# Reordering TensorE's queue in a post-norm decoder layer: score halves, context values and banks

### What is the reference?

```python
Q, K, V = (jnp.einsum('btd,hkd->bthk', x, W) + b for W, b in ((W_Q, b_Q), (W_K, b_K), (W_V, b_V)))
attn = softmax(jnp.einsum('bqhk,bshk->bhqs', Q, K) / sqrt(64))
x = layernorm(x + jnp.einsum('bqhk,hdk->bqd', jnp.einsum('bhqs,bshk->bqhk', attn, V), W_O) + b_O)
q, k, v = ((z @ W.T + b).reshape(16, 128, 16, 64) for z, W, b in ((x, Wq, bq), (ctx, Wk, bk), (ctx, Wv, bv)))
attn = softmax(jnp.einsum('bshd,bsgd->bshg', q, k) / sqrt(64))
out = jnp.einsum('bshg,bsgd->bshd', attn, v).transpose(0, 2, 1, 3).reshape(16, -1, 1024)
x = layernorm(x + out @ Wo.T + bo)
x = layernorm(x + light_out + heavy_out)     # two feed-forward branches, every row is routed
```

### What was edited?

In TensorE's queue the first score half moves up behind the weighted values, ahead of the output projection. The context values move from ahead of the output projection to behind it and the transposes of p2, and the second score half follows them. The two weighted cross sums now stand together ahead of both halves of the cross queries. The first two transposes of p move from the start of a step to the end of the one before, and in the first step block E is projected whole. The transposes of x1 and of x2 go to score banks, the cross queries to banks 2 and 3, the weighted cross sums to 4 and 5. The queues of VectorE, ScalarE and GpSimd are reordered to match. No product, eviction or transfer is added or taken away.

```diff
 
-        V2, O, PT2, X1T, PV2, Q2, O2, S2 = [2, 3], 4, 5, 2, [3, 4], [5, 2], 3, 4
-        BLOCK_BANKS = {"A": [3, 5, 4, 2], "B": [2, 3, 4, 5], "C": [2, 3, 4, 5], "D": [2, 3, 4, 5],
-                       "E": [2, 3, 4, 5], "F": [2, 3, 4, 5]}
+        V2, O, PT2, PV2, Q2, O2, S2 = [2, 3], 4, 5, [4, 5], [2, 3], 2, 4
+        X1T, X2T, X2T_IN_LAST_STEP = 7, 0, 6
+        BLOCK_BANKS = {blk: [2, 3, 4, 5] for blk in "ABCDEF"}
         FIRST_BANKS = S_BANK
...
@@ -306,8 +306,7 @@
                     if d:
 
                         sp.wait_ge(mm_pv2, 2 * s - 2)
-                    else:
-                        sp.wait_ge(v2s_ready, 2 * s)
+                    sp.wait_ge(v2s_ready, 2 * s)
                     for pp in range(2):
                         for j in range(J):
                             for ih in range(IH):
...
+                if d:
+                    over_sum2(s)
                 if a:
 
                     pool.wait_ge(in_xres[par], 16 * (h + 1))
                     nc.gpsimd.tensor_tensor(xres[par][:], xres[par][:], bo_row[:], ALU.add).then_inc(xres_ready, 1)
-                if d:
-                    over_sum2(s)
                 if bc:
                     pool.wait_ge(mv1_ready, s)
...
                     qk_out(0, "B")
                 if static and s == LAST - 1:
                     f_high(0)
-                if bc:
-                    transposed(0)
-                    transposed(1)
+                projecting = phase < 2 and a
+                if bc:
+                    transposed(2)
+                    transposed(3)
                 if phase == 0 and a and bc:
                     qk_out(g, "B")
                 if phase == 1 and a:
                     if static:
                         act.wait_ge(in_bqk2, 32)
                     k2_out(g, "E")
+                if d and projecting:
+                    exp2(s)
                 if phase == 0 and a:
                     qk_out(g, "C")
                 if static and s == 0:
                     split_hi(4)
                     split_hi(5)
-                if bc:
-                    transposed(2)
-                    transposed(3)
-                if d:
-                    exp2(s)
                 if phase == 0 and a:
                     qk_out(g, "D")
                 if phase == 1 and a:
...
                     c_high(0)
                     split_hi(6)
                     split_hi(7)
+                if d and not projecting:
+                    exp2(s)
                 if not static or s > 2:
                     normed_x2(s - 1)
-                    x2_transposed(s - 1, V_BANK[0])
                 if a:
                     exponentials(0)
-                if phase == 0 and bc and a:
-
-                    act.wait_ge(mm_v2, 2 * s)
-                    c_high(g)
+                    exponentials(1)
                 if static and s == LAST - 1:
                     act.wait_ge(in_ffn, 8 * 16)
...
@@ -560,8 +556,14 @@
                 if bc:
                     act.wait_ge(mm_x1t, s)
                     nc.scalar.activation(x1t[:], bank(X1T, T), ACT.Copy).then_inc(x1t_ready, 1)
+                if not static or s > 2:
+                    x2_transposed(s - 1, X2T if a else X2T_IN_LAST_STEP)
                 if a:
-                    exponentials(1)
+                    exponentials(2)
+                if phase == 0 and bc and a:
+
+                    act.wait_ge(mm_v2, 2 * s)
+                    c_high(g)
                 if phase == 3 and not static:
 
                     act.wait_ge(mm_v, 2 * s + 2)
@@ -573,8 +575,9 @@
                         gelu(0, c)
                     f_high(1)
                 if a:
-                    exponentials(2)
                     exponentials(3)
+                    transposed(0)
+                    transposed(1)
                 if phase == 3 and not static:
                     qk_out(g + 1, "A")
...
 
+                def inverse_sums(half):
+                    heads = slice(8 * half, 8 * half + 8)
+                    dve.wait_ge(exp_ready, 4 * s + 2 * half + 2)
+                    nc.vector.reciprocal(row_inv[:, heads], row_sum[:, heads]).then_inc(inv_ready, 1)
+
+                def values2_out(u):
+                    if u == 0 and static and s == 1:
+                        dve.wait_ge(in_bv2, 16)
+                    if u == 0 and d:
+
+                        dve.wait_ge(v2_moved, 16 * 16 * (s - 1))
+                    dve.wait_ge(mm_v2, 2 * s - 2 + u + 1)
+                    nc.vector.tensor_tensor(v2s[:, u * BANK:(u + 1) * BANK], bank(V2[u]),
+                                            bv2_row[:, u * BANK:(u + 1) * BANK], ALU.add).then_inc(v2s_ready, 1)
+
                 if static and s == 0:
                     x_low(0)
...
                 if static and s == 0:
                     split_lo(4)
                     split_lo(5)
-                if d:
+                projecting = phase < 2 and a
+                if d and projecting:
                     sums2(s)
                 if phase == 0 and a:
...
@@ -744,15 +763,12 @@
                                                 bank(PV_BANK[u]).rearrange("p (c t) -> p c t", c=4),
                                                 bv[:, 4 * u:4 * u + 4].unsqueeze(2).to_broadcast([128, 4, T]),
                                                 ALU.add).then_inc(ot_ready, 1)
-                    if static and s == 1:
-                        dve.wait_ge(in_bv2, 16)
-                    if d:
-
-                        dve.wait_ge(v2_moved, 16 * 16 * (s - 1))
-                    for u in range(2):
-                        dve.wait_ge(mm_v2, 2 * s - 2 + u + 1)
-                        nc.vector.tensor_tensor(v2s[:, u * BANK:(u + 1) * BANK], bank(V2[u]),
-                                                bv2_row[:, u * BANK:(u + 1) * BANK], ALU.add).then_inc(v2s_ready, 1)
+                        if u == 0 and d and not projecting:
+                            sums2(s)
+                if a:
+                    score_max(0)
+                    score_max(1)
+                if bc:
                     dve.wait_ge(mm_o, s)
                     dve.wait_ge(xres_ready, s)
                     nc.vector.tensor_tensor(t1[:], bank(O, D), xres[b_par][:], ALU.add).then_inc(sum1_ready, 1)
@@ -766,15 +782,15 @@
                     if static and s == 2:
                         dve.wait_ge(in_mask, 16)
                     block_diagonal(s, 0)
-                if a:
-                    score_max(0)
+                    block_diagonal(s, 1)
                 if bc:
                     dve.wait_ge(rs1_ready, s)
                     nc.vector.tensor_scalar(x1[:], t1[:], mv1[:, 0:1], rs1[:, 0:1], ALU.subtract, ALU.mult).then_inc(x1_ready, 1)
                 if a:
-                    score_max(1)
-                if d:
-                    block_diagonal(s, 1)
+                    inverse_sums(0)
+                if bc:
+                    values2_out(0)
+                    values2_out(1)
                 if a:
                     score_max(2)
...
@@ -789,9 +805,6 @@
                     q2_out(0)
                 if d:
                     regrouped(s)
-                if a:
-                    dve.wait_ge(exp_ready, 4 * s + 2)
-                    nc.vector.reciprocal(row_inv[:, 0:8], row_sum[:, 0:8]).then_inc(inv_ready, 1)
                 if bc:
                     q2_out(1)
                 if phase == 0 and a and bc:
@@ -799,8 +812,7 @@
                 if phase == 3 and not static:
                     qk_out(g + 1, "A")
                 if a:
-                    dve.wait_ge(exp_ready, 4 * s + 4)
-                    nc.vector.reciprocal(row_inv[:, 8:16], row_sum[:, 8:16]).then_inc(inv_ready, 1)
+                    inverse_sums(1)
                 if d:
                     stats2(s, par)
...
@@ -928,7 +940,7 @@
 
             def weighted_v2(s, ih):
 
-                pe.wait_ge(pb_ready, 2 * (s - 2) + ih + 1)
+                pe.wait_ge(pb_ready, 2 * (s - 2) + 2)
                 for n in range(2 * J):
                     j, pp = n // 2, n % 2
...
                     elif phase == 1 and a:
                         read_k2(r, "F")
-                    elif r == 1 and late:
+                    elif r == 0 and late:
 
...
+                def scores(half):
+                    for i in range(8):
+                        hd = 8 * half + i
+                        rows = slice(64 * (i % 2), 64 * (i % 2) + 64)
+                        cols = slice(((hd // 2) * GB + phase) * T, ((hd // 2) * GB + phase + 1) * T)
+                        mm = nc.tensor.matmul(bank(S_BANK[2 * half + i % 2])[:, (i // 2) * T:(i // 2 + 1) * T],
+                                              qt[rows, cols], kt[rows, cols], start=True, stop=True)
+                        if i >= 6:
+                            mm.then_inc(mm_s, 1)
+
+                def project_q2(u):
+
+                    pe.wait_ge(v2s_ready, 2 * s - 2 + u + 1)
```

(208 more changed lines are left out.)

### What does the profiler show before the change?

How to read it: one execution, slowest core, us unless ns; L and a number is a source line. 1 busy time by engine, 2 the same in 40 slices (tenths; PEclk the granted TensorE clock), 3 DMA queues, 4 the chain that set the end, 5 groups by cost and what they waited for, 6 DMA issues and landing times.

```text
span 449.7 us, 14957 instructions
## 1 busy us (share of the span) xinstructions
PE 405.2 (90%) x6068; PEld 350.8 (78%) x6068; DVE 292.0 (65%) x655; ACT 243.2 (54%) x828; POOL 146.4 (33%) x218
## 2 busy tenths in 40 slices
PE   8879799999899999998999989998999999898793
PEld 7668678788788788787888777887977878787672
DVE  3643786774857677776847777757757766837344
ACT  4674637455663654744656374665547366455331
POOL 5030516150341624431413442411515262503022
PEclk9989999999999999999999999999999999999998
DMA  8900201210110202110101112100101020111002
GB/s 240 328 2 1 52 10 44 65 46 2 25 32 8 50 18 85 32 25 7 41 9 28 35 32 72 44 6 14 45 7 38 19 48 15 37 25 25 25 4 68
DMA packets 43594, 19.20 MB, mean 43 GB/s; under 512 B 36544, under 2 KB 40896, under 8 KB 43536
## 3 DMA queue, kind: packets, MB, share of 16 engines
q1 hardware_dynamic: 42688, 16.88, 13.8%
q0 software_dynamic: 560, 1.38, 1.0%
q10 hardware_dynamic: 288, 0.07, 0.1%
HBM read 8.88 MB, written 1.05 MB: 22 GB/s over the span
## 4 chain that ended last, share of the span: by engine, by line
PE 61%; ACT 13%; DVE 11%; POOL 4%; issue 4%; SPq 3%; DMA 2%; POOLq 0%; DVEq 0%; ACTq 0%
ACT p L500 9%; PE ps L919 7%; PE ps L1070 6%; PE ps L1095 6%; PE ps L1017 5%; PE ps L1136 4%; PE ps L899 4%; POOL p L390 4%; PE ps L971 4%; PE ps L900 4%; PE ps L901 4%; PE ps L947 3%; PE ps L938 3%; DVE neg_max L712 3%; SPq L316 2%
## 5 line engine op out<-in xcount | busy, mean ns | idle before, releaser
L500 ACT ACTIVATE p<-ps,neg_max 128x128 f32<-128x128 f32 x256 | 89.9, 384 | 59.5 <-DVE neg_max L712 59.5
L390 POOL TENSOR_TENSOR p<-p,row_inv 128x1024 f32<-128x1024 f32 x32 | 60.7, 1896 | 87.3 <-DVE row_inv L794 75.2
L500 ACT ACTIVATION_READ_ACCUMULATOR p<-ps,neg_max 128x1 f32 x256 | 57.9, 226 | 0.0
L493 ACT ACTIVATE pt<-ps 128x512 f32<-128x512 f32 x64 | 35.0, 602 | 38.6 <-PE ps L1017 38.6
L1136 PE MATMUL ps<-x1t,wq 128*64 128x64 f32 x1024 | 36.6, 224 | 9.6 <-ACT x1t L562 9.6
L1017 PE MATMUL ps<-ident,p 128*128 128x128 f32 x256 | 34.6, 278 | 9.5 <-POOL p L390 9.5
L1136 PEld LDWEIGHTS ps<-x1t,wq 128*64 128x64 f32 x1024 | 32.8, 138 | 13.0 <-DVE pt L664 10.2
L712 DVE TENSOR_REDUCE neg_max<-ps 128x4 f32<-128x512 f32 x64 | 42.0, 680 | 0.2 <-PE ps L1121 0.2
L1017 PEld LDWEIGHTS ps<-ident,p 128*128 128x128 f32 x256 | 27.8, 140 | 14.6 <-POOL p L390 8.9
L743 DVE TENSOR_TENSOR ot<-ps,bv 128x512 f32<-128x512 f32 x32 | 22.0, 689 | 24.5 <-PE ps L1070 24.4
L380 POOL TENSOR_TENSOR ve<-mv,eps 128x1 f32<-128x1 f32 x16 | 3.0, 189 | 105.0 <-DVE mv L764 105.0
(11 more groups left out here) (138 smaller groups left out, 855.3 us busy)
## 6 DMA issues: line engine op xcount, KB each, us to landing
v<-v2s SPq DMA_DIRECT2D x256, 32.0 KB
xg<-x_t SPq DMA_DIRECT2D x4, 256.0 KB, 2.7
pt<-w_qk SPq DMA_DIRECT2D x4, 256.0 KB, 6.8
cg<-ctx_t SPq DMA_DIRECT2D x4, 256.0 KB, 3.1
wo<-w_o SPq DMA_DIRECT2D x2, 512.0 KB, 9.1
out<-x2b SPq DMA_DIRECT2D x4, 256.0 KB, 2.2
xres<-x_nat SPq DMA_DIRECT2D x15, 64.0 KB, 1.7
bv_row<-b_v POOLq DMA_DIRECT2D x1, 512.0 KB, 8.9
```

What stands on the lines that cost most here:

```text
L390: nc.gpsimd.tensor_tensor(ph, ph, row_inv[:, 8 * half:8 * half + 8].unsqueeze(2).to_broadcast([T, 8, T]), ALU.mult).then_inc(p_ready, 1)
L493: nc.scalar.activation(pt[:, u * BANK:(u + 1) * BANK], bank(T_BANK[u]), ACT.Copy).then_inc(pt_ready, 1)
L500: last = nc.scalar.activation(p[:, hd * T:(hd + 1) * T], bank(S_BANK[q])[:, pos * T:(pos + 1) * T], ACT.Exp, bias=neg_max[:, hd:hd + 1], a ...
```

### How long did it take before?

| | before |
|---|---|
| time, median of 3 runs (lowest to highest) | 452.08 us (451.97 to 454.42) |
| profiled execution: time, span | 451.51 us, 449.7 us |
| TensorE matmul busy (share of the span) | 405.2 us (90%) |
| VectorE, ScalarE, GpSimd busy | 292.0, 243.2, 146.4 us (65%, 54%, 33%) |
| mean granted TensorE clock | 0.992 of full speed |
| chain that ended last, by engine | PE 61%, ACT 13%, DVE 11%, POOL 4%, issue 4%, SyncE's queue 3%, DMA 2% |

### Did it help?

The edit saved 2.9% of the run time.

The changed kernel took 440.27 us (439.0 to 441.67, four runs) against 453.25 us for the kernel before (451.97 to 454.73, four runs): a ratio of 0.9713, 95% interval 0.9664 to 0.9763, faster by 13 us. The profiled execution of the changed kernel has a span of 439.8 us, that of the kernel before 449.7 us, so the traces hold 9.9 us of it; the changed kernel's is the slowest of its four runs.

The account below looks back on a forecast made before the run. Looped steps were taken as bound by TensorE in program order, busy 90% of the span. Gains of 9 + 5.5 + 6 us less 6.4 us of charges gave 14 us off 452.1, so 438 us, range 428 to 448.

Parts of the forecast that it names:

- 20.5 us of gains: TensorE waits expected to go: 9 us, 5.5 us and 6 us, for x1t, x1 and GpSimd's multiplied exponentials.
- the wait for x1: TensorE's 5.8 us wait for the normalised block, to be covered by six context-value products and a score half; 5.5 us credited.
- 6 us of waiting for GpSimd: Earlier first score half stops its exponentials queuing before the second half's; 6 of 9.5 us go, the start's share included.
- The wait for x1t: TensorE's 9.6 us wait for the transposed block's copy; both weighted sums before the cross queries remove nearly all, 9 us credited.
- The charge for new waits: VectorE's bias addition before second-half maxima, ScalarE regrouping, block A's banks gated by late-read cross queries: 0.4 us in 16 steps.
- The forecast's way to slower: Second-half maxima behind VectorE's longer queue delay each step's last transposes some 1.6 us: about 458 us; slower 0.08.

Follow-up runs that it names:

- only the first step edited: The changed kernel with the second half of block E in the first step put back between the two pairs of transposes of p; 438.64 us, ratio 0.9721.

### Why was the prediction right, and where its steps failed?

The forecast was 438 us with a range of 428 to 448, 14 us off; measured were 440.27 us, 13 us off. The direction and the main mechanism held. The main cause of the 13 us is that TensorE waits less: with the same 6,068 matmuls and much the same busy time (406.7 us against 405.2), it idles 33.1 us in the trace where it idled 44.5. Four waits shrank by 19.4 us together, those for x1t (8.1), for x1 (5.8), for GpSimd (3.5) and of the cross output projection for ScalarE (2.0), and two grew by 7.0, for ot (4.5) and ahead of block A (from 0.8 to 3.3).

That the total came so near is luck in part. The forecast had 20.5 us of gains and 6.4 of charges, but one gain in it has another cause than it gave, one came to little more than half, one was not in it, and half of the charge lay elsewhere; the loss in the last step, not in the sum, was hidden by a middle that gained more than forecast.

**As forecast: the context values cover the wait for x1.** The forecast put all 5.8 us of that wait behind the context-value products and a score half, and in the changed kernel the wait is gone. With the context values alone put back ahead of the output projection the kernel took 458.4 us, 1.0% slower than the kernel before, and TensorE waited 20.4 us for x1 in 16 waits. So their place is worth 18 us in the new order, three times the wait that it removed: with the first score half moved away, nothing else is left there that is long enough, for x1 is ready some 2.4 us behind the output projection, and the transposes of p2 and one score half take about 1.5.

**The first score half: right place, half of the reason.** The forecast credited it with earlier exponentials alone, 6 us of waiting for GpSimd. In the looped steps that wait did go, 0.65 us in each of 8 steps; in the first three it grew, from 4.3 us (9.5 less these 5.2) to 6.0, so 3.5 us were won of the 6. The chain did get shorter: from the end of the second score half to the end of GpSimd's last product it took, in a looped step of each trace, 9.6 us before, 7.5 after, and 9.1 with the first half put behind the output projection. But the first half's exponentials were not all that stood in front of the second's. In the kernel before they ended at 241.70, and ScalarE then waited for the second weighted sum and copied half of the cross output projection's input before it went on at 243.20:

```profile
242.29 1.13 ACT L458 ACTIVATE ot<-ps 128x512 f32<-128x512 f32 x1 [0.59 <-PE ps L938]
```

What the forecast missed is that this half also stands between the weighted values and the output projection, while VectorE evicts ot. Put behind the output projection, with its maxima, it left the kernel at 480.94 us, with 18.8 us of waiting for ot where the changed kernel has 4.5. The moves hang together: the context values could leave their place ahead of the output projection only because the score half took it.

**The wait for x1t: right size, wrong cause.** The forecast expected nearly all of 9.6 us to go, because both weighted sums stand ahead of the cross queries; it fell to 1.5. But with the sums in turn again the kernel took 441.39 us, the same within its interval, and the wait was 2.0 us: the second sum is not needed. The traces show two other causes. Before, the copy of x1t stood in ScalarE's queue behind exponentials that had just begun, and the first cross queries also waited for VectorE's block diagonal, which read their bank (10.2 us on the weight loads, the same moments):

```profile
PEld ps L1136 <- DVE pt L664: 10.2, 14, 1.1
...
239.37 0.68 DVE L664 TENSOR_TENSOR pt<-ps,mask 128x512 f32<-128x512 f32 x1
240.02 0.29 ACT L562 ACTIVATE x1t<-ps 128x128 f32<-128x128 f32 x1
...
240.45 1.15 PE L1136 MATMUL ps<-x1t,wq 128*64 128x64 f32 x32 [0.52 <-ACT x1t L562]
```

The copy ends at 240.31 and the block diagonal at 240.05, 0.26 us earlier. So, as an estimate from these rows, the block diagonal alone would have left about half of the 0.52 us, and both had to go. In three steps, those with the longest waits (1.03 to 1.04 us), a 0.64 us copy of the context also stood ahead of x1t on ScalarE; the change moved it behind later exponentials. In the changed kernel the exponentials of the first half are done and ScalarE is idle for 1.1 to 1.65 us ahead of the copy in 15 of the 16 steps, and the cross queries have banks 2 and 3. The waiting has turned round. How much each gave was not separated by a run. The Trainium skill, in "Trainium Architecture — The Big Picture", section "Inside one NeuronCore", says that each engine has its own instruction stream and meets the others only through semaphores; the trace agrees: the same copy of some 0.28 us cost TensorE 9.6 us in 15 waits behind the exponentials, and 1.5 us in two in the changed kernel, 1.07 of them in the last step, the only one in which ScalarE is not idle ahead of it.

**A wait that no step of the forecast had.** The cross output projection waited 2.6 us for ScalarE's copy of its input before and 0.6 us after. In the changed kernel the two transposes of p stand ahead of it, 1.0 us of work; with the weighted sums in turn again the wait was gone too, so their place is not the reason. No run puts these transposes back, so this cause is argued and not shown.

**The charge for new waits, 6.4 us, was near, but half of it lay elsewhere.** It was spread as 0.4 us over 16 steps. Measured were 3.3 us for block A, whose banks, as forecast, wait for the cross queries to be read, in three steps, and 4.5 us for ot, 2.9 of them in the last step, which the forecast did not name. VectorE's longer queue ahead of the second maxima cost TensorE next to nothing in the looped steps: in 8 of them the transposes start 0.05 to 0.06 us behind the end of GpSimd's product, and no more than 0.05 behind the product ahead of them. The forecast's way to slower, in which that chain delays every step, was that close, but did not come. The step with block A shows the charge best; in the changed kernel's trace:

```profile
173.33 2.02 PE L1115 MATMUL ps<-wo,ot 128*128 128x128 f32 x16 [0.60 <-DVE ot L762]
...
183.12 0.48 PE L911 MATMUL ps<-xg_hi,wqk_hi 128*128 128x512 f32 x1 [0.55 <-DVE qt L708]
...
184.62 0.50 PE L911 MATMUL ps<-xg_hi,wqk_hi 128*128 128x512 f32 x1 [0.56 <-DVE qt L708]
```

These 1.7 us eat what that step gained: it takes 22.63 us after and 22.56 before.

**The last step: not in the sum.** The 12 middle steps (from the cross scores of step 3 to those of step 15) gained 16.2 us, more than the forecast for the whole kernel. The last step then lost 5.0, because an order made for full steps leaves steps that lack a stage without cover: it has no score half ahead of its output projection, so TensorE waited 2.88 us for ot and went on at half clock. About 1.8 of the 5.0 us are the clock's: with only the first step edited, the last step had the same wait, kept the full clock and took 25.81 us instead of 27.65. With that step in its old order, feed-forward products included, the kernel took 436.24 us and the step 23.26. With the context values and the cross sums of that step alone put back the wait only moved from ot to x1, and the time did not change measurably. The 1.2 us that the start lost are not shown to come from the order: they arose ahead of the first scores, whose start differs by up to 2.8 us between traces of kernels that are the same up to there.

### What carries over to other kernels?

A product that can run at any time is a cover: put it where the chain through the other engines is longest, and ask of each one that you move what it covered where it stood, for moves that gain 13 us together can lose time if one of them is left out: here the kernel without the move of the context values was 1.0% slower than the one before. Read who is idle ahead of a short copy: where its engine waits for the producer, only the copy's own delay is left to cover, and one product does that here (0.41 us of waiting in the first step with cross queries, where none stands between, and no wait in the looped steps). An order tuned for the looped steps has to be looked at again in the first and the last, where a stage is missing and a single uncovered wait can also cost the clock.

### What was not expected of the hardware?

The length of a wait does not settle here whether the clock falls behind it. In the last step the changed kernel waited 2.88 us, and the granted clock then was 0.50, the 1.2 GHz level, through the whole output projection (3.75 us) and most of the context values. With the weighted sums in turn, a wait of 2.90 us there was followed by 0.50 only late in the output projection (2.59 us). With only the first step edited, the same wait of 2.87 us in the same place was followed by full clock:

```profile
372.56 2.02 PE L1115 MATMUL ps<-wo,ot 128*128 128x128 f32 x16 [2.87 <-DVE ot L762]
...
374.00:376.00 2.00, 2.00 (x14) 1.58 (x12) 1.24 (x4) 0.00 (x0) 0.32 (x2) 1.00 0.00 0
```

The Trainium skill, in "TensorE: Matmul & The Clock Gate", section "What's actually happening", says of a kernel's start that the number of products at the low clock varies between runs of one kernel; these traces show such a variation for a fall in the middle of a kernel. On the output projection alone the difference was 3.75 - 2.02 = 1.73 us. A sum over waits like these should hold such a cost as a chance, not as a certainty.
